# Two gated layers begun on the first half of the tokens, four slots for gated products, regrouped roots and exponentials

### What is the reference?

```python
xn = _layernorm(x)
s = _L0_attn_ref(xn, Wq, Wk, Wv, Wo)        # linear attention, 16 heads of 128, 4 key heads
g = _silu(_L0_ffn_ref(xn, ...))             # top 2 of 8 experts (176 wide) + shared expert (352)
x = x + s * g
xn = _layernorm(x)
s = _L1_attn_ref(xn, W_in, W_out, ...)      # state space layer: 32 heads, states 64 x 64,
                                            # decay = exp(-exp(a_log)), inner norm, out projection
g = _silu(_L1_ffn_ref(xn, ...))             # int weights, silu(gate) * up -> down, 704 wide
x = x + s * g
```

### What was edited?

The first gated layer takes the order that the second already has: (tile 0, first half), (tile 1, first half), then the second halves. Its first unit begins after four normed chunks, without the barrier that stood behind the first norm; the other four chunks are normed beside it, and their transposes stand between the gate and the up product of the second unit. The router follows when all chunks are there, and the routing runs beside more units. `silu_g`, `hid` and `hidT` have four slots in place of two, used in turn. At the seam to the second gated layer the residual add goes from VectorE to GpSimd, the first SiLU stands ahead of the four roots of the second half, the moments of those four chunks are grouped, and the decay's exponentials on ScalarE, the prefix and the suffix of the decays stand one unit or more later.

```diff
-PHASES = 3
+PHASES = 2
 CONSTS = 9
 RAWS = KVH + HP
 EARLY_NORM = 6
+SLOTS = 4
...
 def unit(b, k, hf):
-    u = 2 * (b * NF + k) + hf
-    return u + {(NF0, 1): 1, (NF0 + 1, 0): -1}.get((k, hf), 0)
+    return 2 * (b * NF + k) + hf + {(0, 1): 1, (1, 0): -1, (NF0, 1): 1, (NF0 + 1, 0): -1}.get((k, hf), 0)
 def before(b, k, hf):
-    return unit(b, k - 1, hf) if k > 0 else unit(b, k, hf) - 2
+    return unit(b, k - 1, hf) if k > 0 else 2 * b * NF + hf - 2
+
+
+def slot(b, k, hf):
+    return unit(b, k, hf) % SLOTS
+
+
+ORDER = [(0, 0), (1, 0), (0, 1), (1, 1)] + [(k, hf) for k in range(2, NF0) for hf in range(2)]
...
-        silu_g = shared("silu_g", [P, 2, HALF])
-        hid = shared("hid", [P, 2, HALF])
-        hidT = [shared(f"hidT_{s}", [P, 2, HALF], F32R) for s in ("hi", "lo")]
+        silu_g = shared("silu_g", [P, SLOTS, HALF])
+        hid = shared("hid", [P, SLOTS, HALF])
+        hidT = [shared(f"hidT_{s}", [P, SLOTS, HALF], F32R) for s in ("hi", "lo")]
...
+                for x, (k, hf) in enumerate(ORDER):
+                    e, sl = k - SHARED_TILES, slot(b, k, hf)
+                    if e >= 0 and hf == 0:
                         landed[e % 2] += len(expert_rows(F0[k]))
                         pool.wait_ge(comb_in[e % 2], 16 * (b * COMB_LOADS[e % 2] + landed[e % 2]))
-                    for hf in range(2):
-                        u = 2 * (b * NF + k) + hf
-                        if e >= 0:
-                            pool.wait_ge(f_silu.sem, f_silu.done(u))
-                            nc.gpsimd.tensor_tensor(silu_g[:, hf, :], silu_g[:, hf, :], comb[:, e % 2, hf * HALF:(hf + 1) * HALF], ALU.mult).then_inc(f_comb.sem, 1)
-                        if k + 1 < NF0:
-                            weights_lo(k + 1, hf)
-                        else:
-                            qkv_lo(0, hf)
+                    if e >= 0:
+                        pool.wait_ge(f_silu.sem, f_silu.done(unit(b, k, hf)))
+                        nc.gpsimd.tensor_tensor(silu_g[:, sl, :], silu_g[:, sl, :], comb[:, e % 2, hf * HALF:(hf + 1) * HALF], ALU.mult).then_inc(f_comb.sem, 1)
+                    if x > 1 and x // 2 + 1 < NF0:
+                        weights_lo(x // 2 + 1, x % 2)
+                    elif x > 1:
+                        qkv_lo(0, hf)
...
+                    pool.wait_ge(o_sg.sem, o_sg.done(b * NC + c))
+                    nc.gpsimd.tensor_tensor(x_res[:, c, :], sg[:, c % 4, :], x_res[:, c, :], ALU.add).then_inc(o_res.sem, 1)
...
-                    pool.wait_ge(f_hid.sem, f_hid.done(2 * (b * NF + NF0)))
                     nc.gpsimd.memset(w[:, :, P - 1:P], 1.0)
                     nc.gpsimd.tensor_copy(w[:, :, 0:P - 1], dec_t[:].rearrange("p (c t) -> p c t", t=P)[:, :, 1:P]).then_inc(suffix_step, 1)
                     for k in range(SUFFIX - 1):
                         reach = 1 << k
-                        pool.wait_ge(f_hid.sem, f_hid.done(2 * (b * NF + NF0) + 1 + k))
+                        pool.wait_ge(f_hid.sem, f_hid.done(2 * (b * NF + NF0) + 3 + k // 2))
...
+            def gate_up(b, k, hf, together=False, between=None):
...
+                    if j == 0 and between is not None:
+                        between()
...
-                for c in range(NC):
+                def ln_ready(c):
+                    pe.wait_ge(ln_hi.sem, ln_hi.done(b * 2 * NC + c))
+                    pe.wait_ge(ln_lo.sem, ln_lo.done(b * 2 * NC + c))
+
+                def ln_turned(c):
                     ln_transposes(b * 2 * NC + c, c % 2, 6)
-                end_phase(pe, b, 0)
-
-
+
+                for c in range(4):
+                    ln_turned(c)
+                ln_ready(3)
+                gate_up(b, 0, 0)
+                gate_up(b, 1, 0, between=lambda: (ln_turned(4), ln_turned(5)))
+                ln_turned(6)
+                ln_turned(7)
+                ln_ready(7)
                 for hf in range(2):
-                    mm = three_passes(ps[0:NE, 2 + hf, :], lambda l, k: router[l][:, k, :],
+                    mm = three_passes(ps[0:NE, 4 + hf, :], lambda l, k: router[l][:, k, :],
                                       lambda r, k: xnT[r][:, k, hf * HALF:(hf + 1) * HALF])
                 mm.then_inc(rt_mm.sem, 1)
-                gate_up(b, 0, 0)
+                gate_up(b, 0, 1)
                 pe.wait_ge(rt_copy.sem, rt_copy.done(b))
                 for c in range(NC):
-                    mm = nc.tensor.transpose(ps[:, 2, c * NE:(c + 1) * NE], rt_T[:, c * P:(c + 1) * P], ident4[0:NE, 0:NE])
+                    mm = nc.tensor.transpose(ps[:, 6, c * NE:(c + 1) * NE], rt_T[:, c * P:(c + 1) * P], ident4[0:NE, 0:NE])
                 mm.then_inc(rt_logits.sem, 1)
-                pe.wait_ge(rt_dve.sem, rt_dve.done(b * 9))
-                gate_up(b, 0, 1)
-                for u in range(2 * NF0 - 2):
-                    if u == 2:
+                for x in range(2 * NF0 - 2):
+                    k, hf = ORDER[x]
+                    if x == 2:
+                        gate_up(b, *ffn0(3))
+                    if x == 4:
+                        pe.wait_ge(rt_combcopy.sem, rt_combcopy.done(b))
+                    if x >= 2:
+                        gate_up(b, *ffn0(x + 2))
+                    if x == 2:
+                        pe.wait_ge(rt_dve.sem, rt_dve.done(b * 9))
+                    if x == 3:
                         pe.wait_ge(own_dve, 2 * b + 2)
-                        pe.wait_ge(f_hid.sem, f_hid.done(2 * b * NF + 2))
+                        pe.wait_ge(f_hid.sem, f_hid.done(unit(b, 2, 0)))
                         for c in range(NC):
                             mm = nc.tensor.matmul(ps[0:NE, c // 4, c % 4 * P:(c % 4 + 1) * P], combine[:, c, :], ident4[:, 0:P],
                                                   start=True, stop=True)
                         mm.then_inc(rt_combT.sem, 1)
-                        down(b, 1, 0, False, False)
-                        pe.wait_ge(rt_combcopy.sem, rt_combcopy.done(b))
-                        gate_up(b, 2, 0)
-                        continue
-                    gate_up(b, (u + 2) // 2, u % 2)
-                    down(b, u // 2, u % 2, u < 2, False)
-
+                    down(b, k, hf, k == 0, False)
...
                 gate_up(b, NF0, 0)
-                ln_turned(4)
                 decay(0)
-                ln_turned(5)
-                gate_up(b, NF0 + 1, 0)
-                ln_turned(6)
-                ln_turned(7)
+                gate_up(b, NF0 + 1, 0, between=lambda: (ln2_turned(4), ln2_turned(5)))
+                ln2_turned(6)
+                ln2_turned(7)
                 decay(1).then_inc(s_loga.sem, 1)
                 gate_up(b, *ffn1(2))
...
+                act.wait_ge(f_hid.sem, f_hid.done(unit(b, k, hf) - SLOTS))
+                nc.scalar.activation(silu_g[0:rows, slot(b, k, hf), :], ps[0:rows, 2 * hf, :], ACT.Silu, scale=scale).then_inc(f_silu.sem, 1)
...
-                    if 0 <= t < 12 and t % 3 == 0:
-                        ln_std_of(n1 + t // 3, t // 3 % 2)
+                    if 0 <= t < 12 and t % 3 == 1:
+                        ln_std_of(n1 + t // 3, t // 3)
...
-                for c in range(4, NC + 2):
-                    if c == 7:
-                        silu(b, NF0, 0, s_gu[:, 0, 0:1])
-                    if c < NC:
-                        ln_std_of(n1 + c, c % 2)
-                    if c >= 6:
-                        ln_hi_of(n1 + c - 2, c - 2, c % 2, 3)
+                silu(b, NF0, 0, s_gu[:, 0, 0:1])
+                for c in range(4, NC):
+                    ln_std_of(n1 + c, c)
+                for c in range(4, NC):
+                    ln_hi_of(n1 + c, c, c % 2, 3)
...
-                for c in range(NC):
+                for c in range(4):
                     ln_std_of(b * 2 * NC + c, c)
                 for c in range(NC):
+                    if c == 4:
+                        weights_hi0(b, 1, 0)
+                        weights_hi0(b, 1, 1)
+                        silu(b, 0, 0)
+                        for late in range(4, NC):
+                            ln_std_of(b * 2 * NC + late, late)
                     ln_hi_of(b * 2 * NC + c, c, c % 2, 6)
                     if c == 0:
                         weights_hi0(b, 0, 0)
                         weights_hi0(b, 0, 1)
-                end_phase(act, b, 0)
-
-
-                act.wait_ge(rt_mm.sem, rt_mm.done(b))
-                nc.scalar.activation(rt_T[:].rearrange("p (h t) -> p h t", h=2), ps[0:NE, 2:4, :], ACT.Copy).then_inc(rt_copy.sem, 1)
-                silu(b, 0, 0)
-                act.wait_ge(rt_dve.sem, rt_dve.done(b * 9 + 2))
-                nc.scalar.activation(rt_l[:], rt_l[:], ACT.Exp).then_inc(rt_exp.sem, 1)
...
-                for u in range(2 * NF0):
-                    k, hf = u // 2, u % 2
-                    if u > 0:
+                for x, (k, hf) in enumerate(ORDER):
+                    if x > 0:
                         silu(b, k, hf)
-                    if u == 2:
```

(184 more changed lines are left out.)

6 lines of the change are left out of this document (2 added, 4 removed).

### What does the profiler show before the change?

How to read it: one execution, slowest core, us unless ns; L and a number is a source line. 1 busy time by engine, 2 the same in 40 slices (tenths; PEclk the granted TensorE clock), 3 DMA queues, 4 the chain that set the end, 5 groups by cost and what they waited for, 6 DMA issues and landing times.

```text
span 1739.7 us, 30452 instructions
## 1 busy us (share of the span) xinstructions
PE 1618.2 (93%) x11324; PEld 1353.3 (78%) x11324; DVE 1173.7 (67%) x2049; ACT 786.7 (45%) x1449; POOL 734.5 (42%) x564
## 2 busy tenths in 40 slices
PE   5998899897899999999969989999978999999988
PEld 3887777796788888887948867777967888888878
DVE  4235788674667788887843358886746677777767
ACT  4334455454344444444634345554443444444445
POOL 1455444450324445444514544445412344445535
PEclk9999999999999999999979999999998999999999
DMA  2233010000153344441023330100002444434400
GB/s 78 88 113 134 19 37 1 1 10 10 64 170 122 122 124 138 137 125 50 13 73 107 106 121 19 37 1 2 11 10 76 161 133 133 132 122 131 136 27 25
DMA packets 60066, 135.74 MB, mean 78 GB/s; under 512 B 8128, under 2 KB 12736, under 8 KB 59408
## 3 DMA queue, kind: packets, MB, share of 16 engines
q1 hardware_dynamic: 59920, 133.79, 24.1%
HBM read 130.81 MB, written 2.95 MB: 77 GB/s over the span
## 4 chain that ended last, share of the span: by engine, by line
PE 66%; DVE 12%; POOL 8%; issue 6%; ACT 6%; DMA 1%; SPq 0%; DVEq 0%; ACTq 0%; POOLq 0%
PE ps L587 31%; PE ps L646 5%; PE ps L958 4%; PE ps L982 4%; PE ps L684 3%; POOL silu_g L480 3%; PE ps L920 3%; PE ps L994 3%; POOL fw_lo L460 2%; POOL rb L493 2%; DVE hid L1440 2%; PE ps L622 2%; PE ps L969 2%; PE ps L813 2%; PE ps L814 2%
## 5 line engine op out<-in xcount | busy, mean ns | idle before, releaser
L587 PE MATMUL ps<-xnT_hi,w_in_hi 128*128 128x512 f32 x512 | 222.5, 435 | 0.0
L587 PE MATMUL ps<-xnT_lo,w_in_hi 128*128 128x512 f32 x512 | 203.5, 397 | 0.0
L587 PE MATMUL ps<-xnT_hi,w_in_lo 128*128 128x512 f32 x512 | 202.7, 396 | 0.0
L493 POOL TENSOR_TENSOR rb<-ra,rb 128x512 f32<-128x512 f32 x80 | 118.0, 1475 | 189.6 <-DVE rb L1656 189.6
L451 POOL TENSOR_TENSOR w_in_lo<-w_raw,w_in_hi 128x1024 fp32r<-128x1024 f32 x32 | 84.4, 2637 | 223.9 <-ACT w_in_hi L1040 223.9
L1778 DVE TENSOR_TENSOR_SCAN lmat<-dec,ident 128x512 f32<-128x512 f32 x128 | 160.6, 1294 | 0.0
L1440 DVE TENSOR_TENSOR hid<-ps,silu_g 128x512 f32<-128x512 f32 (+1 forms) x80 | 55.1, 689 | 151.6 <-POOL silu_g L480 98.6
L587 PE MATMUL ps<-xnT_hi,fw_hi 128*128 128x512 f32 x312 | 130.7, 419 | 22.7 <-DVE hid L1440 12.2
L550 POOL TENSOR_TENSOR yt<-yg,sz 128x512 f32<-128x512 f32 x64 | 83.5, 1304 | 155.9 <-ACT sz L1359 149.0
L460 POOL TENSOR_TENSOR fw_lo<-fw_raw,fw_hi 128x512 fp32r<-128x512 f32 (+1 forms) x56 | 62.7, 1121 | 184.2 <-ACT fw_hi L1069 133.6
L587 PE MATMUL ps<-xnT_lo,fw_hi 128*128 128x512 f32 x312 | 127.1, 408 | 0.0
(11 more groups left out here) (203 smaller groups left out, 4678.8 us busy)
## 6 DMA issues: line engine op xcount, KB each, us to landing
dec<-dec_dram SPq DMA_DIRECT2D x64, 512.0 KB, 3.8
w_raw<-in_w_in SPq DMA_DIRECT2D x32, 512.0 KB, 4.9
wdec<-dec_dram SPq DMA_DIRECT2D x128, 128.0 KB, 3.9
pdec<-dec_dram SPq DMA_DIRECT2D x128, 128.0 KB, 3.7
fw_raw<-in_fw SPq DMA_DIRECT2D x40, 384.0 KB, 3.1
w_raw<-in_w_qkv SPq DMA_DIRECT2D x8, 768.0 KB, 4.3
comb<-comb_dram SPq DMA_DIRECT2D x8, 512.0 KB, 3.7
w_out<-in_w_o SPq DMA_DIRECT2D x2, 2048.0 KB, 12.5
```

The costliest lines, as they stand in the source:

```text
L493: nc.gpsimd.tensor_tensor(rb[:, k], ra[:, k], rb[:, k], ALU.add).then_inc(a_rot.sem, 1)
L587: mm = nc.tensor.matmul(out, left(l, k), right(r, k), start=(j == 0), stop=(j == len(steps) - 1))
```

### What were the times without the change?

| what | value |
|---|---|
| times of three runs | 1744.57, 1738.91 and 1746.1 us, median 1744.57 us |
| profiled execution | 1741.61 us, span in the trace 1739.7 us |
| busy: PE, PEld | 1618.2 us (93%), 1353.3 us (78%) |
| busy: DVE, ACT, POOL | 1173.7 us (67%), 786.7 us (45%), 734.5 us (42%) |
| chain that ended last | PE 66%, DVE 12%, POOL 8%, issue 6%, ACT 6%, DMA 1% |
| mean granted TensorE clock | 0.979 |

### Faster or slower?

New time over old: 0.9837, so faster.

The changed kernel takes 1714.54 us (median of 4 runs, 1709.99 to 1716.97) against 1742.21 us (median of 4 runs of the kernel before, 1738.91 to 1746.1, taken beside it): a ratio of 0.9837, with a 95% interval of 0.9805 to 0.987. The forecast was 1716 us. The profiled execution took 1715.68 us, 1713.8 us of span.

The account below looks back on a forecast made before the run. The prediction took TensorE to bound the kernel almost everywhere. Starts at 2 x 5 us and seams at 2 x 10 us sum to 30 us, cut to 28, giving 1716 us, range 1702 to 1734.

Parts of the forecast that it names:

- less 2 us: Whole kernel: a little taken off the 30 us sum for colder clock and GpSimd's slower adds, leaving 28 us.
- Two thirds should come back: 10 us in each batch: Seam to the second gated layer: of 36.5 us TensorE loses 15 us, and 10 us per batch return.
- The first SiLU no longer waits behind the roots, the residual add leaves VectorE: Seam to the second gated layer: SiLU and VectorE freed earlier, within the 10 us per batch; no size of its own.
- The decay's exponentials stand behind one more unit, so that two products cover them: Second gated layer: with the SiLU and residual add changes, addresses most of the 12.2 us in four waits on VectorE's gated product.
- Four slots in place of two change little: Steady loop: more slots change little, since TensorE already runs back to back there; no size given.
- Later prefix and suffix work should still be done before the state scan: Second gated layer: the decays' delayed prefix and suffix still finish before the state scan; no cost given.
- 5 us net, in each batch: Each batch's first gated layer: early first-half products and down products covering the routing, against a later second-half norm, gain 5 us.
- TensorE's part: First gated layer's start: two first-half products (5.6 us) move ahead and down products cover the routing; 27 of 35.5 us were work.
- The strongest way to the other side: Late routing delays combine weights, second norm costs 8 us net per batch, table loads eat the second layer's gain: 1758 us; slower 0.06.

### Why was the prediction right?

The forecast was 28 us less, from two seams at 10 us each and two starts at 5 us each, less 2 us. Measured were 27.7 us between the medians, and in the profiled executions 26.0 us: 20.4 from the seams and 6.3 from the starts, less 0.7 elsewhere.

**The main cause is the seam to the second gated layer.** From the last output projection to the first state space product the kernel needs 63.9 and 63.7 us in its two batches where it needed 73.8 and 74.2 us: 20.4 of the 26.0 us. Three things in it were undone one by one, and they add up to it: with residual add, roots and transposes as before the stretch grew by 4.8 and 4.2 us, with the decay's exponentials as before by 3.8 and 2.9 us, with the slots of the gated products given by token half by 3.0 and 2.6 us; together 11.6 and 9.7 us against 9.9 and 10.5.

**"Two thirds should come back: 10 us in each batch"** came out at 9.9 and 10.5 us, but not where the forecast looked. It counted 15 us of lost time between the second unit's product and the fourth tile's, and gave no working for the two thirds. Between these two products the kernel gained 7.8 and 6.7 us (36.5 to 28.7 us in batch one). Another 3.7 us in each batch came ahead of them, between the output projection and the second unit, and in batch one 1.6 us went back behind them. That the sum is 10 is in part luck.

**"The first SiLU no longer waits behind the roots, the residual add leaves VectorE"** held: the second unit's product starts 4.8 us behind the output projection in place of 8.5. Which of the parts of this step did it was not taken apart.

**"The decay's exponentials stand behind one more unit, so that two products cover them"** held too: the pair of products that stood behind them in batch one starts without a wait, where it waited 3.60 us, and takes 5.59 us in place of 8.45. ScalarE works in order, and each change of function between SiLU, exponential and SiLU costs it a table load of 1.28 us ahead of the work. The Trainium skill, "ScalarE: Activation LUTs", section "What ACT_TABLE_LOAD costs", gives about 1.28 us for the load and 1.38 us more for a drain, 2.66 us in all. The trace agrees on the load but shows no such drain: with the exponentials back in their place, the first begins 0.01 us behind the load's end, and the load 0.02 us behind the operation before it, so the switch costs 1.3 us here.

**"Four slots in place of two change little"** was right on the number and missed the index. With two slots in place of four the seams stay at 63.9 us. But the change also gives slots by turn and no longer by token half, and the seam's first two units are of the same half: by half, the second unit's high and low parts wait for the first unit's down product. That is worth 2.6 to 3.0 us in each batch, and without it the seam's change alone gave 6.4 and 7.0 us, 1728.31 us in all. The forecast put these microseconds down to SiLU and exponentials.

**"Later prefix and suffix work should still be done before the state scan"** held for the scan but is not free. GpSimd's suffix steps run in pairs beside VectorE's low parts, and VectorE needs 2.69 us for a low part that takes 0.68 us alone, and 1.69 us for one that takes 0.75 us. TensorE waits 4.56 us before the fourth tile, where it waited 3.4 us before the change, and the next unit, at the lower clock, takes 5.46 and 4.59 us in place of 2.79. With the steps paced singly that wait fell to 0.89 us, and only 1.7 and 0.3 us came of it, since the suffix then ends too late for the last unit.

**"5 us net, in each batch"**, at the starts, was the mis-sized term: the profiled execution gained 2.4 us before batch one's attention and 3.9 us before batch two's. TensorE's part was right: at the start of batch two the fourth tile's product, which the forecast calls the third's, stands 5.8 us earlier, with first-half products ahead of the second half's norm and down products over the routing. What failed is the step from there on. The routing ends later than before (in batch one the combine weights are turned from 49.34 to 51.20 us, where it was 44.45 to 46.31), and GpSimd, which the forecast's sum left out of the first expert tiles, now stands 4.1 us idle in each batch until their transfer through DRAM has landed. Behind it TensorE stands 2.16 and 1.62 us for the next tile's weights, whose load goes out behind that trip. That the load's place in the queue is the cause was not tried.

How much is lost differs between executions. Four variants with the same code in this part needed 147.1 to 147.5 us from the launch to the first attention product, where the changed kernel's profiled execution needed 150.0 and the kernel before 152.4, so the gain there is 2.4 to 5.3 us; before batch two's attention the five gained 3.4 to 4.4 us. In batch one the profiled execution lost these 2.5 to 2.9 us at one place: the product behind that wait started 1.0 to 1.4 us later than in the four, and the granted clock then fell (0.77 from 65 to 70 us), so its unit took 4.4 us, where the clock stayed at 1.00 in the four and the unit took 2.9:

```profile
63.41 0.47 PE L596 MATMUL ps<-xnT_hi,fw_hi 128*128 128x512 f32 x1 [2.16 <-issue]
```

The strongest way to the other side was named rightly, late combine weights, and was real, but in batch two it cost 1.9 us (TensorE's 5.8 less the 3.9 that were left) and not 8, and the second layer's gain was not eaten.

### What carries over to other kernels?

Read a seam by the time its bounding engine loses over the whole of it, and then look at each in-order queue for what stands ahead of the one operation that releases that engine: a group of roots, a pair of exponentials with two table loads, or a slot that is still taken. When the order of units changes, check that buffers are given by the new order: more buffers did nothing at the seams here, and the right index gave 2.6 to 3.0 us in each. Work that is moved out of the way goes beside something else: ask whom it holds up there, and which transfer at its end it makes late.

### What did the hardware show?

- VectorE's operations with two SBUF inputs took 2.2 and 4 times their time beside GpSimd's two-input products (0.75 to 1.69 us, 0.68 to 2.69 us). The Trainium skill, "GPSIMD Engine Reference", section "Specifications", says that GpSimd's SBUF interfaces are shared with VectorE and names instructions with two SBUF inputs among those that contend; the trace agrees, with these numbers. The rows look like a wait for the step and not like a slower pace: in the traces of the kernel before, the changed one and the one with single steps, each such operation of 512 columns that began during a suffix step ended 0.55 us behind the end of a step (434.65 behind 434.09, 439.56 behind 439.01 with single steps). So its price is what is left of the step that it meets.
- After 4.56 us without work the granted clock was 0.50 (1.2 GHz) over the next unit, which took 5.46 us in place of 2.79: more than half of the wait again. The same wait in batch two was followed by 4.59 us, so one such row is not a fixed price.
- Executions of equal code differ by 3 us in one stretch: about 1 us by when weights were ready, and 1.5 us by whether the clock fell behind the wait. Stretches of a trace, compared one by one, showed effects that four runs of the whole kernel did not.
